# Sums of states one step behind the products instead of two, in a selective-scan stage

**Profiler page.** How to read it: one execution, slowest core, us unless ns; L and a number is a source line. 1 busy time by engine, 2 the same in 40 slices (tenths; PEclk the granted TensorE clock), 3 DMA queues, 4 the chain that set the end, 5 groups by cost and what they waited for, 6 DMA issues and landing times.

```text
span 12509.7 us, 98440 instructions
## 1 busy us (share of the span) xinstructions
PE 9038.2 (72%) x27707; PEld 4462.4 (36%) x27707; DVE 10127.4 (81%) x11113; ACT 7579.7 (61%) x9119; POOL 6120.8 (49%) x2671
## 2 busy tenths in 40 slices
PE   4444599977777777777776777777677677777999
PEld 3322367742222223222222222222222222224776
DVE  7766832249999999999999999999999999995222
ACT  1222233357777777777777777777777777774333
POOL 0000000027667676676776767677676776763000
PEclk7666699988888888888888888888888888888999
DMA  1000000027777777777777777777777777773000
GB/s 33 0 0 0 0 0 0 0 93 256 250 247 254 252 249 250 253 250 248 256 252 249 251 254 250 250 255 251 248 253 250 250 253 253 251 250 133 0 0 13
DMA packets 679384, 2207.06 MB, mean 176 GB/s; under 512 B 105081, under 2 KB 140090, under 8 KB 679018
## 3 DMA queue, kind: packets, MB, share of 16 engines
q1 hardware_dynamic: 679018, 2203.03, 51.4%
HBM read 2190.16 MB, written 12.58 MB: 176 GB/s over the span
## 4 chain that ended last, share of the span: by engine, by line
DVE 61%; PE 24%; issue 11%; ACT 3%; DVEq 1%; SPq 0%; POOL 0%; DMA 0%; ACTq 0%; POOLq 0%
DVE arena L1616 25%; DVE psum L1606 17%; PE psum L840 8%; PE psum L830 7%; DVE arena L1583 4%; PE psum L1260 2%; DVE arena L1598 2%; DVE arena L1592 2%; PE psum L1203 2%; DVE stats L1556 1%; DVE arena L1524 1%; PE psum L1258 1%; DVE arena L1581 1%; DVEq L1615 1%; DVE arena L124 1%
## 5 line engine op out<-in xcount | busy, mean ns | idle before, releaser
L1468 POOL TENSOR_TENSOR arena<-arena 128x1024 f32<-128x1024 f32 x2048 | 5369.8, 2625 | 2551.5 <-DVE arena L1616 1556.0
L1260 PE MATMUL psum<-arena,ident 128*128 128x512 f32 x8192 | 4578.5, 682 | 1716.0 <-POOL arena L1468 1712.9
L1616 DVE TENSOR_TENSOR_SCAN arena<-arena,psum 128x1024 f32<-128x1024 f32 x2048 | 4681.1, 2286 | 258.6 <-DVE psum L1606 3.9
L1382 ACT ACTIVATE psum<-arena 128x1024 f32<-128x1024 f32 x2048 | 2098.4, 1025 | 2033.4 <-DVE arena L1616 2030.0
L1260 PEld LDWEIGHTS psum<-arena,ident 128*128 128x128 f32 x8192 | 1572.6, 210 | 4271.8 <-POOL arena L1468 2749.6
L1606 DVE TENSOR_TENSOR psum<-arena,psum 128x1024 f32<-128x1024 f32 x2048 | 2487.2, 1214 | 33.0 <-ACT psum L1382 30.5
L1375 ACT ACTIVATE arena<-arena,m_col 128x1024 f32<-128x1024 f32 x2048 | 2323.0, 1137 | 4.2 <-POOL arena L1494 1.9
L884 ACT ACTIVATE arena<-psum,b 128x512 f32<-128x512 f32 x1024 | 700.7, 687 | 1109.4 <-PE psum L830 1107.0
L1476 POOL TENSOR_TENSOR arena<-arena,minus_one 128x8 f32<-128x8 f32 x88 | 18.2, 207 | 2696.6 <-DVE arena L1565 2696.6
L792 DVE SCALAR_TENSOR_TENSOR arena<-psum,route,arena 128x128 f32<-128x128 f32 x1024 | 286.9, 344 | 1153.0 <-PE psum L840 1146.5
L840 PEld LDWEIGHTS psum<-arena 128*128 128x128 f32 x8192 | 985.6, 198 | 164.0 <-issue 105.1
(11 more groups left out here) (194 smaller groups left out, 8572.9 us busy)
## 6 DMA issues: line engine op xcount, KB each, us to landing
arena<-bc_rows SPq DMA_DIRECT2D x4096, 512.0 KB, 4.6
arena<-in_L_attn_fw_in_W_dram SPq DMA_DIRECT2D x32, 256.0 KB
arena<-in_L_attn_bw_in_W_dram SPq DMA_DIRECT2D x32, 256.0 KB
bc_rows<-arena SPq DMA_DIRECT2D x64, 128.0 KB, 1.9
x<-in_L_attn_x_dram SPq DMA_DIRECT2D x8, 512.0 KB, 7.2
arena<-in_L_ffn_w_dram SPq DMA_DIRECT2D x2, 2048.0 KB, 8.9
arena<-in_L_attn_fw_out_W_dram SPq DMA_DIRECT2D x32, 128.0 KB
arena<-in_L_attn_bw_out_W_dram SPq DMA_DIRECT2D x32, 128.0 KB
```

The lines of the kernel that those rows point to most:

```text
L1260: last = nc.tensor.matmul(y_bank[:, cols[g]], ident[:, :], prod[:, q % BUFS, cols[g]], start=False, stop=(s == STATE - 1))
L1382: act.activation(slot_bank[q % 2], b_all[:, q % B_BUFS, :], ACT.Copy).then_inc(b_copied, 1)
L1468: pool.tensor_tensor(prod[:, q % BUFS, :], state[:, q % BUFS, :], c_all[:, q % C_BUFS, :], ALU.mult).then_inc(multiplied, 1)
L1616: nc.vector.tensor_tensor_scan(state[:, q % BUFS, along], decay[:, along], driven[:, along], 0.0, ALU.mult, ALU.add).then_inc(scanned, 1)
```

**Timings so far.**

- time, median of 3 runs: 12506.06 us (12504.07 to 12510.01)
- profiled execution, its own time: 12511.41 us
- its span in the trace: 12509.7 us
- VectorE busy over the span: 10127.4 us (81%)
- TensorE matmul busy: 9038.2 us (72%)
- ScalarE busy: 7579.7 us (61%)
- GpSimd busy: 6120.8 us (49%)
- VectorE busy between 6050 and 6600 us: 531.07 us of 550
- TensorE matmul, ScalarE, GpSimd in the same stretch: 388.91, 401.67, 385.55 us

**Computes.**

```python
xz = x @ inW.T
u, z = jnp.split(xz, 2, axis=-1)
u = silu(causal_conv4(u) + cb)
dtr, Bm, Cm = jnp.split(u @ xpW.T, [R, R + S], axis=-1)
dt = softplus(dtr @ dtW.T + dtb)
def step(h, inp):
    dt_t, B_t, C_t, u_t = inp
    h = jnp.exp(dt_t[..., None] * A) * h + (dt_t * u_t)[..., None] * B_t[:, None, :]
    return h, jnp.einsum('bds,bs->bd', h, C_t)
y = ys + u * Dp
y = y * silu(z)
return y @ outW.T
```

**Patch.**

`SUM_LAG` goes from 2 to 1. `T_OUT` and `T_UPDATE` are `SUM_LAG + 1` and `SUM_LAG + 2`, and the other constants `T_...` follow from them, so all move to one step earlier, except the start of the second half's dt work, which stays at step 0 of the next unit (`T_DT = (T_XPROJ + 2, PER_UNIT)`). The gate stands at `t % STATE == SUM_LAG`. TensorE's order within a step changes too.

```diff
-        SUM_LAG = 2
+        SUM_LAG = 1
...
-                if q >= SUM_LAG:
-                    sum_states(q - SUM_LAG, 0)
                 for p in pieces[0:1]:
                     make(*p)
                 if q >= SUM_LAG:
-                    sum_states(q - SUM_LAG, 1)
+                    for g in range(2):
+                        sum_states(q - SUM_LAG, g)
                 for p in pieces[1:]:
                     make(*p)
```

**Forecast.** The prediction took VectorE to bound the scan stack. To 12506 us it added 19 us for later projection pieces and took off 10 us of old slot waits, giving 12515 us, range 12475 to 12580 us.

**Outcome.** The kernel needs nearly the same time, 0.3% more.

The changed kernel takes 12543.11 us (median of 8 runs, 12539.82 to 12546.37) against 12504.9 us of the kernel before on the same chip. The ratio is 1.003 with a 95% interval of 1.0019 to 1.0041, so it is slower by 38 us. The profiled execution has a span of 12538.1 us.

The account below looks back on a forecast made before the run.

Parts of the forecast that it names:

- VectorE bounds the stack: Scan stack: a bare step costs VectorE about 3.5 us, against 2.63 us for GpSimd's product.
- what GpSimd wins is worth nothing by itself: GpSimd in the scan stack: much of its 677.3 us wait for sums should go, without gain since GpSimd is not the limit.
- The gate one step earlier: Gate: still about 7 us after its half's last scan, against 2.6 us product and some 2 us sums; no VectorE wait.
- The later second piece: TensorE's second projection piece per step, behind a fresher sum: about 3 us later, mostly hidden, leaving 0.3 us per unit, 19 us.
- The slack of 1.97 us: ScalarE's slot copy, in the stretch shown, ended 1.97 us before VectorE used it; taken to hide part of the piece's delay.
- the old slot waits: VectorE's waits for ScalarE's slot copies, 30.5 us in 64 units; some 10 us of them were forecast to go.
- VectorE's overlap with GpSimd: VectorE operations on SBUF overlapping GpSimd less: 15 us gone, counted only in the faster alternative.
- the sentence on the other side: Strongest faster case: 30 us of waits and 15 us of overlap gone, 12461 us; faster by over 0.2% had chance 0.13.

**Why the prediction came close for partly wrong reasons.**

12515 us was predicted with a range of 12475 to 12580, and 12543 us was measured. The likeliest case, at 0.55, was a time within 0.2% of the kernel before; slower by over 0.2%, which came, had 0.32. The forecast was 9 us slower where 38 were measured. That it came this close is luck: the waits rose by 119.9 us instead of 9, and VectorE's busy time fell by 90.6 us where the sum had nothing.

The main cause of the slowdown is TensorE's queue. A step of the unit makes up to two pieces of a projection, and with the sums one step behind the products the second piece stands behind a sum whose product is fresh. ScalarE waits for the piece, and the next slot copy comes late for VectorE. With the second piece put ahead of the sums and nothing else changed the kernel took 12447.5 us, 96 us less than the changed kernel and 57 less than the kernel before. TensorE's new order is not worse than its old one: with the old order and the lag of one step the kernel took 12834.9 us, as there the first piece stands behind a fresh sum too. So it is the fresh sum ahead of a piece that costs.

- *VectorE bounds the stack, and what GpSimd wins is worth nothing by itself.* The first half held, the second only for the wait itself, as the last point shows. GpSimd's wait for sums fell from 677.3 to 5.2 us, and VectorE was busy for 8304 of 8725 us from its first to its last scan.
- *The gate one step earlier does not make VectorE wait.* This held. In the changed kernel VectorE waited at the gate once, 4.6 us behind the last unit, as before.
- *The later second piece costs 0.3 us per unit, 19 us in all.* This is the term that was mis-sized. Slot waits in the steps concerned are 98.2 us, 1.5 us per unit. The slack of 1.97 us that the prediction used was read from a unit that has no second norm. In the units that have one, ScalarE applies it for 3.17 us right behind the late last piece of the input projection, and there VectorE waited up to 3.6 us at once, 69.7 us in all. GpSimd makes the scale of that norm ahead of the product, which delays the sum and the piece behind it by up to 1.1 us more in 21 units. The other 28.5 us are 0.46 us in almost every unit, in step 8, behind the unit's own norm. They stayed when the pieces were put first (28.5 us) and went when the schedule was put back by a step, so they come from the move of the schedule and not from the late piece.
- *About 10 us of the old slot waits go.* All 27.5 us did.
- *Nothing was foreseen at the output projection.* There VectorE waited 47.5 us instead of 3.2. The move put the first residual update into step 3, ahead of VectorE's softplus operation, which stays in step 4 and had covered the projection. With both updates behind that operation the changed kernel took 12468 us, 75 less. Of these the waits account for 44; about 12 more show in the one trace taken, and the rest was not settled. On top of the pieces put first the same edit gave 31 us (12416.8 against 12447.5).
- *VectorE's overlap with GpSimd was put at 15 us, and only in the sentence on the other side.* It was 90.6 us of busy time, and this is the step of the prediction that failed outright: the sum had this term at nothing. In the kernel before, the first sum of a half waits for the gate, the sums free GpSimd's buffers late, its product therefore starts late, and the softplus operation of VectorE falls into it and is held. With the lag of one step the product is no longer late, and the operation takes 1.20 instead of 2.60 us in 63 cases, 87.9 us less. With the schedule put back and only the lag kept it stayed at 1.20 us. With the lag of two steps and the operation merely put ahead of the scan it took 1.24 us, and the kernel 12436.9 us, 68 less than before. So ending GpSimd's wait did gain time, by way of what its late product held up. The trace of the kernel before had the sign of it: durations of one operation from 1200 to 3126 ns for the same shape.

Together that is 90.6 us less of busy time, 119.9 us more of waits and 0.4 of small gaps: 29.7 us from the first scan to the last, where the profiled executions differ by 28.4.

The Trainium skill, "SBUF — State Buffer", section "Who interferes with whom", says that a VectorE instruction with two inputs in SBUF and a GpSimd instruction that reads SBUF exclude each other, and that whichever is issued first goes through while the other blocks. This case's traces agree: the softplus operation has two SBUF inputs, and in the kernel before it ended 1.08 us after GpSimd's product in each of 63 overlaps. So does VectorE's multiply dt*u, with two SBUF inputs as well, in each of 127. By this rule the prediction would have had to ask where GpSimd's product lies when each such operation starts.

**What to carry to other kernels.**

A step taken out of a lag moves the work in every queue that is served in order. Before doing it, look for each item that ends up behind a fresh wait, and for the item that stood as cover between a producer and its reader. Slack must be read in the unit with the most extra work, not in a typical one. Look at minimum, median and maximum of each operation on the bounding engine: a spread of more than two to one in the same shape was a wait written down as busy time here, and moving that one operation gave 68 us, more than the whole change moved.

**What the runs showed of the hardware that was not expected.**

A held instruction is shown as longer and not as waiting, on both engines. In the changed kernel GpSimd's product starts 0.21 us after a convolution step of VectorE, which reads two SBUF tiles and takes its usual 1.26 us (start us, us, instruction):

```profile
3435.99 1.26 DVE L1582 SCALAR_TENSOR_TENSOR arena<-arena,m_col 128x1024 f32<-128x1024 f32 x1
```

```profile
3432.54 2.35 POOL L1467 TENSOR_TENSOR arena<-arena 128x1024 f32<-128x1024 f32 x1
3436.20 3.25 POOL L1467 TENSOR_TENSOR arena<-arena 128x1024 f32<-128x1024 f32 x1 [1.31 <-DVE arena L1615]
```

The product takes 3.25 us where an undisturbed one, as the first of these, takes 2.35. There it is GpSimd that is held, and VectorE loses nothing. The same holds for 357 products of this trace that start during such a convolution step: they take 3.26 us on average.

The change took away only one of the holds on VectorE. Its multiply dt*u starts during a product of GpSimd in 127 of 128 cases in both kernels, and takes 1.85 us on average in them before and 1.76 after, against 1.23 in the one other. That makes 80 us of such holds in the busy time before and 67 after. No run moved this operation.

TensorE was granted more clock although it waited more for products. The mean was 0.851 before and 0.882 after, and its matmuls took 130 us less. TensorE's waits for products are more and shorter now, 1268 with 1.76 us on average against 899 with 1.91. Ahead of the B/C projection its matmuls waited 367.0 us in all before and 64.7 after, and they took 829 ns on average before and 649 after. That the clock rose because of this is likely, but no run tests it. In the kernel with the schedule put back, the first two matmuls after a wait of 5.94 us took 2.04 us, and two of the same kind 3.2 us later 1.02. That is twice the time, as at 1.2 and 2.4 GHz. VectorE bounds the stack, so this helps only where it waits for a piece, and no run here took that part by itself.
